# Softmax sums gathered in 32 rows per head group, int8 weight scale made in two other groups, and a new order at the switch from attention to experts

### Which function is being tuned?

```python
x = x + _L0_xattn_ref(_layernorm(x), ctx, itok, Wq, Wkv, Wo)          # 4 keys per token, softmax
x = x + _L0_ffn_ref(_layernorm(x), rhs)
x = x + _L1_xattn_ref(_layernorm(x), ctx, ctx, in_w, in_b, out_w, out_b)  # 128 keys, softmax
x = x + _L1_ffn_ref(_layernorm(x), w_switch, b_switch, w1, b1, w2, b2)

def _L0_ffn_ref(lhs, rhs):
    lhs_scale = _absmax_scale(lhs, (2,))
    rhs_scale = _absmax_scale(rhs, (0,))      # one scale for each column: max(|column|, 1e-12) / 127
    q_lhs = clip(round(lhs / lhs_scale), -127, 127)
    q_rhs = clip(round(rhs / rhs_scale), -127, 127)
    return (q_lhs @ q_rhs) * lhs_scale * rhs_scale

def _L1_ffn_ref(x, w_switch, b_switch, w1, b1, w2, b2):
    probs = softmax(x @ w_switch + b_switch)
    pmax, routes = probs.max(-1), probs.argmax(-1)
    oh = one_hot(routes)
    pos = (cumsum(oh, axis=0) * oh).sum(-1) - 1
    keep = pos < capacity                     # capacity = 256
    slot = where(keep, routes * capacity + pos, E * capacity)
    buf = zeros(E * capacity + 1, D).at[slot].set(x)
    h = relu(buf_e @ w1 + b1)
    y = h @ w2 + b2
    out = where(keep, y[slot], x)
    return out * (pmax / stop_gradient(pmax))
```

### Which lines change?

- Softmax sums: instead of 4 products of 512 columns per chunk m (4 heads), 16 products of 128 columns, with a window of ones_row as weights, put the sum of subtile j of chunk m in row 8m+j of its head group (and again in row 8m+j+4), so that the bank has 128 columns in use and the two reciprocals of a group take 64 columns each. The last group (LAST) keeps the old form. The store to inv_scratch takes 128 rows of 128 columns instead of 16 rows of 512, and the loads back read pieces of 512 columns.
- In layer 1 the store and loads of the inverse are issued ahead of the loads of x.
- The int8 weights' maxima move to pass 0; their transposes, scale and inverse go to the start of pass 1 and from o_bank to sum_bank.
- The last group's rows get a buffer of their own, the one from which the residual is read; order of work, waits and loads at the switch to the experts are new, and the slot rows are loaded before the last plain rows are stored.

```diff
@@ -46,7 +46,7 @@
     slots_dram = nc.dram_tensor("slots_scratch", [E * CAP, ROW], fp32, kind="Internal").ap()
-    inv_dram = nc.dram_tensor("inv_scratch", [2, HPC, KC * SUP], fp32, kind="Internal").ap()
+    inv_dram = nc.dram_tensor("inv_scratch", [2, HPC, KC, 2 * SUP], fp32, kind="Internal").ap()
     x_tiles = x.rearrange("(n p) d -> n p d", p=P)
@@ -91,7 +91,7 @@
         cT_lo = sb("cT_lo", [P, KC, SUP], f32r)
-        xb = sb("xb", [P, NSUB, D], fp32)
+        xb_rows = sb("xb", [P, NSUB, ROW], fp32)
         xs0 = sb("xs0", [P, NSUB, ROW], fp32)
@@ -100,6 +100,7 @@
         ones_sum = sb("ones_sum", [KEYS, KC, HD], fp32)
+        ones_row = sb("ones_row", [KEYS, 2 * HD], fp32)
         q_sets = sb("q_sets", [P, 2, SUP], bf16)
...
@@ -146,11 +148,11 @@
         w_stage = xs1[:, :, :].rearrange("p a b -> p (a b)")[:, 0:KC * D].rearrange("p (k n) -> p k n", k=KC)
-        bv_sb = rscale
         bo_sb = zrow[:, 0:D]
...
         wv_stage = (c_raw[:, 0:KC, :], xs0[:, :, 0:D])
-        ctxT_sb = xb[:, 0:2, :].rearrange("p a (c n) -> p (a c) n", c=2)
+        xb = xb_rows[:, :, 0:D]
+        ctxT_sb = xb_rows[:, :, :].rearrange("p a b -> p (a b)")[:, 0:KC * B * KEYS].rearrange("p (k n) -> p k n", k=KC)
@@ -176,6 +178,8 @@
+            if s == LAST:
+                return xb_rows
             return xs0 if s < NSUP or (s - NSUP) % 2 else xs1
@@ -194,9 +198,9 @@
         tok = mb("tok", [P, RT, ROW], fp32)
-        tokn = mb("tokn", [P, RT, ROW], fp32)
         b2_sb = mb("b2_sb", [P, D], fp32)
         y_sb = mb("y_sb", [P, RT, D], fp32)
+        tokn = mb("tokn", [P, RT, ROW], fp32)
         tok_id = mb("tok_id", [P, RT], u32)
@@ -262,13 +266,13 @@
             sem("r_slot"), sem("r_plain"))
-        plain_store, plain_late = sem("plain_store"), sem("plain_late")
-        slot_store = [sem("slot_store0"), sem("slot_store1")]
+        plain_store, plain_late, plain_end = sem("plain_store"), sem("plain_late"), sem("plain_end")
+        slot_store, slot_head = [sem("slot_store0"), sem("slot_store1")], sem("slot_head")
         w_load = [[sem(f"w{n}_load{r}") for r in range(NR)] for n in (1, 2)]
...
         tokn_load, tok_load, b2_load = sem("tokn_load"), sem("tok_load"), sem("b2_load")
-        e_xn, scattered, spread_done = sem("e_xn"), sem("scattered"), sem("spread_done")
+        e_xn, spread_done = sem("e_xn"), sem("spread_done")
         e_T, e_T_hi, e_T_lo = sem("e_T"), sem("e_T_hi"), sem("e_T_lo")
@@ -277,8 +281,9 @@
         PLAIN_ALL = 16 * NSUB * (NSUP - 2)
-        LATE_ALL = 16 * NSUB * 2
+        LATE_ALL = 16 * NSUB
         SLOTS_ALL = 16 * NT
+        SLOTS_HEAD = 16 * (NSUB - 1)
@@ -389,12 +394,14 @@
                 sp.wait_ge(inv_done, 2 * (s + 1))
-                load(inv_dram[s % 2, :, :].rearrange("g (m n) -> (g m) n", m=KC), inv[0:P:8, :], inv_store)
+                load(inv_dram[s % 2, :, :, :].rearrange("g m (r n) -> (g m r) n", r=2 * NSUB), inv[:, 0:P], inv_store)
                 sp.wait_ge(inv_store, 16 * (s + 1))
                 wait(sp, o_done, NSUB * s)
+                if s == 0:
+                    sp.wait_ge(rhs_T, 1)
                 for g in range(HPC):
-                    load(c_of(s)[0][head(g), :, :].rearrange("p m n -> p (m n)"),
-                         inv_dram[s % 2, g:g + 1, :].to_broadcast([HD, KC * SUP]), invb_load)
+                    load(c_of(s)[0][head(g), :, :],
+                         inv_dram[s % 2, g:g + 1, :, 0:SUP].to_broadcast([HD, KC, SUP]), invb_load)
@@ -403,12 +410,11 @@
                 sp.wait_ge(r_plain, n + 1)
-                load(out_tiles[n, :, :], xn_of(s)[:, j, :], plain_store if s < LAST - 1 else plain_late)
+                load(out_tiles[n, :, :], xn_of(s)[:, j, :], plain_store if s < LAST - 1 else plain_late if s < LAST else plain_end)
...
                 F, X, O, TT = i + 1, i + 2, i - 1, i - 2
-                inverse_first = real(O) and not (real(TT) and layer(TT) == 1)
-                if inverse_first:
+                if real(O):
                     inverse_rows(O)
@@ -431,8 +437,6 @@
                     load(bo_sb, bo1.to_broadcast([P, D]), ld_w["bo"])
-                if real(O) and not inverse_first:
-                    inverse_rows(O)
                 if i == 1:
@@ -456,31 +460,32 @@
             bias_rows(LAST - 1, NSUB - 1)
-            bias_rows(LAST, 0)
-            bias_rows(LAST, 1)
-            bias_rows(LAST, 2)
-            bias_rows(LAST, 3)
+            sp.wait_ge(q_done, KC * NS)
+            for u in range(NU // 2):
+                w1_load(0, u)
+            for j in range(NSUB):
+                bias_rows(LAST, j)
+            sp.wait_ge(c_mul, KC * NS)
+            for u in range(NU // 2, NU):
+                w1_load(0, u)
             for j in range(NSUB):
                 plain_rows(LAST - 2, j)
-            sp.wait_ge(q_done, KC * NS)
-            for u in range(NU):
-                if u == NU // 2:
-                    sp.wait_ge(c_mul, KC * NS)
-                w1_load(0, u)
-            for j in range(NSUB):
-                plain_rows(LAST - 1, j)
             sp.wait_ge(st_done, HPC * KC * NS)
...
             for j in range(NSUB):
+                plain_rows(LAST - 1, j)
+
+            sp.wait_ge(slot_store[0], SLOTS_ALL // 2)
+            sp.wait_ge(slot_store[1], SLOTS_ALL // 2 - SLOTS_HEAD)
+            sp.wait_ge(slot_head, SLOTS_HEAD)
+            rows_load(0)
+            for j in range(NSUB):
                 plain_rows(LAST, j)
-
-            sp.wait_ge(slot_store[0], SLOTS_ALL // 2)
-            sp.wait_ge(slot_store[1], SLOTS_ALL // 2)
             sp.wait_ge(plain_store, PLAIN_ALL)
             sp.wait_ge(plain_late, LATE_ALL)
-            rows_load(0)
+            sp.wait_ge(plain_end, LATE_ALL)
             expert(0, True, units=False)
@@ -559,7 +564,10 @@
             g_.memset(magic[:, 1:2], -MAGIC)
-            step(g_.memset(ones_sum[:, :, :], 0.0))
+            g_.memset(ones_sum[:, :, :], 0.0)
+            step(g_.memset(ones_row[:, :], 0.0))
+            g_.memset(ones_row[:, HD:HD + 1], 1.0)
+            g_.memset(ones_row[:, HD + NSUB:HD + NSUB + 1], 1.0)
             for m in range(KC):
@@ -612,7 +620,8 @@
                         slots_dram, bass.IndirectOffsetOnAxis(ap=slot[:, s % 2, j:j + 1], axis=0),
-                        xs_of(s)[:, j, :], None, bounds_check=E * CAP - 1, oob_is_err=False).then_inc(slot_store[s % 2], 16)
+                        xs_of(s)[:, j, :], None, bounds_check=E * CAP - 1, oob_is_err=False).then_inc(
+                            slot_head if s == LAST and j < NSUB - 1 else slot_store[s % 2], 16)
...
@@ -970,10 +979,10 @@
             w2_high(0, 0)
-            act.wait_ge(plain_store, PLAIN_ALL)
-            act.wait_ge(plain_late, LATE_ALL)
+            act.wait_ge(r_plain, NSUB * NSUP)
             act.wait_ge(slot_store[0], SLOTS_ALL // 2)
-            act.wait_ge(slot_store[1], SLOTS_ALL // 2)
+            act.wait_ge(slot_store[1], SLOTS_ALL // 2 - SLOTS_HEAD)
+            act.wait_ge(slot_head, SLOTS_HEAD)
             w1_high(0, 0)
@@ -1069,22 +1078,22 @@
                 dve.wait_ge(ld_w["rhs"], 16)
-                dve.wait_ge(k_done, 2 * KC)
-                v.tensor_reduce(xn[:, 0, :], w_stage.rearrange("p k n -> p n k"), AX.X, ALU.max,
+                v.tensor_reduce(c_full[:, 0, :], w_stage.rearrange("p k n -> p n k"), AX.X, ALU.max,
                                 apply_absolute_value=True).then_inc(rhs_amax, 1)
...
                 dve.wait_ge(rhs_T, 1)
-                v.tensor_reduce(amax[:, :], o_bank[:, :].rearrange("p (c k) -> p c k", c=KC), AX.X,
+                v.tensor_reduce(amax[:, :], sum_bank[:, :].rearrange("p (c k) -> p c k", c=KC), AX.X,
                                 ALU.max).then_inc(rhs_col, 1)
...
                 dve.wait_ge(rhs_row, 1)
-                step(v.tensor_scalar(rscale[:, :], o_bank[:, :], 1e-12, float(np.float32(1) / np.float32(127)),
+                step(v.tensor_scalar(rscale[:, :], sum_bank[:, :], 1e-12, float(np.float32(1) / np.float32(127)),
                                      ALU.max, ALU.mult))
...
             def rhs_inverse():
+                dve.wait_ge(k_done, 2 * KC)
                 step(v.reciprocal(xn[:, 1, :], rscale[:, :]))
@@ -1155,7 +1164,8 @@
-                half = slice(SUP // 2 * h, SUP // 2 * (h + 1))
+                n = SUP if s == LAST else P
+                half = slice(n // 2 * h, n // 2 * (h + 1))
                 if h == 0:
@@ -1190,11 +1200,10 @@
                     dve.wait_ge(xb_biased, NSUB * (s - NSUP) + j + 1)
-                    wait(dve, slot_store[s % 2], 16 * NSUB * ((s - NSUP) // 2))
+                    if s < LAST:
+                        wait(dve, slot_store[s % 2], 16 * NSUB * ((s - NSUP) // 2))
                     if s in (NSUP, NSUP + 1):
                         dve.wait_ge(x2_store[j], 16 * NSUP)
-                    if s == LAST:
-                        dve.wait_ge(r_plain, NSUB * (LAST - 1 - NSUP))
```

(100 more changed lines are left out.)

### Where does the old version spend its time?

The page is one execution under the profiler, slowest core; times in us unless marked ns, Lnnn a source line. Parts: engine busy times, 40 slices in busy tenths (PEclk is TensorE's granted clock), DMA queues, the critical chain, the costliest instruction groups (busy, mean ns, idle before and its releaser), DMA issues.

```text
span 1259.2 us, 23424 instructions
## 1 busy us (share of the span) xinstructions
PE 1154.3 (92%) x8848; PEld 853.0 (68%) x8864; DVE 899.3 (71%) x1548; ACT 677.0 (54%) x1037; POOL 296.9 (24%) x315
## 2 busy tenths in 40 slices
PE   6889899999999999899999998952999999999996
PEld 5655556656656556566667665541999999999995
DVE  5647987787788688889898987655565555665662
ACT  3344366566575675655655563522556465565561
POOL 6330323424420211421331323123010210210210
PEclk9799899999999999999999999985999999999999
DMA  9113034353341531333243323156737746845810
GB/s 312 42 35 110 26 120 116 113 161 94 100 146 36 160 110 43 114 99 114 87 139 116 96 61 112 35 184 233 264 101 276 263 151 236 290 161 200 309 39 17
DMA packets 84638, 170.59 MB, mean 135 GB/s; under 512 B 9140, under 2 KB 9780, under 8 KB 82625
## 3 DMA queue, kind: packets, MB, share of 16 engines
q1 hardware_dynamic: 80704, 161.15, 39.4%
q0 software_dynamic: 3840, 8.18, 1.8%
HBM read 139.63 MB, written 34.14 MB: 138 GB/s over the span
## 4 chain that ended last, share of the span: by engine, by line
PE 58%; DVE 25%; issue 6%; ACT 5%; DMA 4%; POOL 1%; SPq 0%; DVEq 0%; POOLq 0%; ACTq 0%
PE bank L297 14%; PE bank L298 13%; PE bank L299 13%; DVE negm L1102 9%; PE bank L1672 3%; DVE inv L1162 2%; DVE cT_lo L1181 2%; PE bank L1750 2%; PE bank L1698 2%; DVE xs L1198 2%; PE bank L1702 2%; DMA c_full<-inv_scratch 1%; ACT probs L692 1%; PE bank L1568 1%; PE bank L1580 1%
## 5 line engine op out<-in xcount | busy, mean ns | idle before, releaser
L692 ACT ACTIVATE probs<-bank 128x512 f32<-128x512 f32 x256 | 131.8, 604 | 73.5 <-PE bank L1679 73.5
L1102 DVE TENSOR_REDUCE negm<-bank 128x4 f32<-128x512 f32 x256 | 158.6, 683 | 12.4 <-PE bank L1635 10.8
L297 PE MATMUL bank<-tT_hi,w_hi 128*128 128x256 f32 x512 | 145.7, 285 | 2.0 <-DVE tT_lo L1494 2.0
L299 PE MATMUL bank<-tT_hi,w_lo 128*128 128x256 f32 x512 | 145.7, 285 | 0.0
L298 PE MATMUL bank<-tT_lo,w_hi 128*128 128x256 f32 x512 | 145.7, 284 | 0.0
L1488 DVE TENSOR_TENSOR w_lo<-w_raw,w_hi 128x2048 fp32r<-128x2048 f32 x32 | 73.3, 2290 | 71.6 <-ACT w_hi L949 71.6
L664 POOL DMA_INDIRECT out<-y_sb,tok_id x16 | 41.4, 2590 | 343.4 <-DVE y_sb L1520 341.0
L297 PE MATMUL bank<-xT_hi,wq_hi 128*128 128x512 f32 x256 | 108.1, 422 | 3.2 <-DVE qT_lo L1149 1.4
L949 ACT ACTIVATE w_hi<-w_raw 128x2048 fp32r<-128x2048 f32 x32 | 61.2, 1913 | 87.5 <-PE bank L299 84.3
L297 PE MATMUL bank<-wo_hi,cT_hi 128*128 128x512 f32 x240 | 102.2, 426 | 1.5 <-DVE xs L1198 1.5
L297 PEld LDWEIGHTS bank<-tT_hi,w_hi 128*128 128x128 f32 x512 | 99.0, 193 | 3.5 <-issue 2.3
(11 more groups left out here) (241 smaller groups left out, 2617.4 us busy)
## 6 DMA issues: line engine op xcount, KB each, us to landing
w_raw<-in_w SPq DMA_DIRECT2D x64, 1024.0 KB, 11.3
c_full<-inv_scratch SPq DMA_DIRECT2D x60, 256.0 KB, 4.5
xa<-in_x SPq DMA_DIRECT2D x32, 256.0 KB, 5.6
xb<-in_x SPq DMA_DIRECT2D x32, 256.0 KB, 2.8
x_scratch<-xs SPq DMA_DIRECT2D x32, 256.0 KB, 2.7
xa<-x_scratch SPq DMA_DIRECT2D x32, 256.0 KB, 5.2
xb<-x_scratch SPq DMA_DIRECT2D x32, 256.0 KB, 2.8
out<-xn SPq DMA_DIRECT2D x28, 256.0 KB
```

Source lines behind the costliest of these rows:

```text
L297: nc.tensor.matmul(out, a_hi, b_hi, start=start, stop=False)
L299: return nc.tensor.matmul(out, a_lo, b_hi, start=False, stop=stop)
L692: a.activation(probs[:, g, :], st_bank[g][:, :], ACT.Exp).then_inc(exp_done, 1)
L1102: v.tensor_reduce(negm[:, :, g, m], r_bank(m, g)[:, :].rearrange("p (j k) -> p j k", j=NSUB), AX.X, ALU.max, negate=True).then_inc(max_don ...
```

### What were the times without the change?

| what | value |
| --- | --- |
| median of 3 executions | 1263.28 us (1258.93 to 1263.33) |
| profiled execution | 1261.0 us, span 1259.2 us |
| PE busy | 1154.3 us (92%) |
| PE weight load busy | 853.0 us (68%) |
| VectorE (DVE) busy | 899.3 us (71%) |
| ScalarE (ACT) busy | 677.0 us (54%) |
| GpSimd (POOL) busy | 296.9 us (24%) |
| mean granted TensorE clock | 0.969 |
| DMA | 170.59 MB, mean 135 GB/s |

### Faster or slower?

The kernel now needs 1.0% less time.

| what | before | after |
| --- | --- | --- |
| median | 1263.28 us (1258.93 to 1264.63, 6 runs) | 1249.82 us (1245.75 to 1252.83, 6 runs) |
| ratio after/before | | 0.9896, 95% interval 0.9874 to 0.9919 |
| span of the profiled execution | 1259.2 us | 1251.0 us |
| VectorE busy | 899.3 us | 860.1 us |
| PE busy | 1154.3 us | 1161.1 us |

What follows compares the result with a forecast made beforehand. It took layer 0 to be bound by VectorE's path, layer 1 by TensorE, the switch by single steps. Gains of 13 + 2 + 4 + 15 = 34 us, less some for new waits, gave 1263.3 - 32 = 1231 us, range 1219 to 1246.

Steps and rivals of the forecast that it cites:

- The switch to the experts: Passage from attention to the experts: the last group's residual in place and earlier slot-row loads save 15 us together.
- the 11 and 4 us of the forecast: At the switch: 11 us from the residual no longer waiting for a scatter, 4 us from loading slot rows earlier.
- The int8 scale: First period, group 0 to 1: 54.3 us against 48.2 us, of which about 4 us was expected back.
- Short reciprocals in layer 0: Layer-0 groups, path through VectorE: reciprocals 2.5 us shorter, about 1.9 us less in seven groups, 13 us.
- Layer 1: Layer-1 groups: at most 1.0 us of TensorE slack less 0.6 us for the sums, 2 us less over six groups.
- The way to the other side: Softmax sums: sixteen short products overlap badly, 0.9 us more a chunk, 54 us, ending at 1283 us; chance of slower 0.03.
- the 0.6 us per group: Softmax sums on TensorE: 16 short products take 1.01 us a chunk against 0.86 us, 0.6 us more a group.

### Why was the prediction wrong?

The prediction had 1231 us (1219 to 1246); 1249.8 us was measured, ratio 0.9896 (0.9874 to 0.9919). The direction was right, the size was not: 13.5 us less by the medians where 32 us less were forecast. It summed four gains; two held and two failed. The main cause of the small gain has two parts of nearly the same size: a new order of VectorE's work in layer 1 made TensorE wait and lose its clock, which cost 8 to 9 us by the medians, and the shorter reciprocals gave layer 0 1.8 us instead of 13.

**The switch to the experts: 15 us forecast, 14.1 us measured.** From the last group's first reciprocal to the first expert product it took 73.5 us before and 59.4 us after. The last group's residual no longer waits for a scatter (9.38 us of idle VectorE before), and the plain store of 7.55 us has left the chain ahead of the load of the slot rows. This step held in its size; the runs that kept the kernel before and changed only the sums or only the order of layer 1 took 74.4 and 72.7 us here, so neither of those made it. How it divides into the 11 and 4 us of the forecast was not tested.

**The int8 scale: 4 us forecast, 4.9 us measured.** The period from group 0 to group 1 fell from 54.25 to 49.31 us, and stayed at 54.2 us in the two runs without this part of the change. This step held.

**Short reciprocals in layer 0: 13 us forecast, 1.8 us measured** from group 1 to group 9. This step failed. The prediction let the path of a layer-0 group run through VectorE's reciprocals. The pair did shrink as said, from 3.37 to 0.97 us a group, but the path did not run through it. The prediction read one pass, the last but one with int8 work, where TensorE was busy for 44.77 of 48.20 us, and took it for all. In an ordinary pass of layer 0 TensorE is busy for 2 us more. Busy time by stretch, before and then after:

```profile
207.53:255.98 48.45, 46.93 (x419) 29.93 (x420) 39.01 (x70) 30.20 (x51) 16.97 (x17) 1.00 0.43 136
```

```profile
202.56:251.00 48.44, 47.12 (x518) 32.57 (x517) 36.76 (x71) 30.09 (x51) 16.98 (x17) 1.00 0.43 139
```

VectorE had 2.25 us less work and the period stayed at 48.4 us. VectorE's waits for TensorE's int8 products tell where the time went, before and then after:

```profile
DVE xn L1232 <- PE bank L1750: 1.2, 2, 0.8
```

```profile
DVE xn L1241 <- PE bank L1765: 3.1, 2, 2.3
```

TensorE, for its part, waited 0.8 us a pass for VectorE's row maxima in both kernels. Even the pass that the prediction had read fell only from 48.18 to 47.96 us. With the sums in 16 short products and the short reciprocals put alone into the kernel before, groups 1 to 7 took 294.4 us against 294.2 us, and the kernel was 0.34% slower (ratio 1.0034, 1.0006 to 1.0063).

**Layer 1: 2 us less forecast, 11.7 us more measured.** This step failed too. The four passes that both route a group and load the next x went from 182.5 to 197.2 us, 14.6 us more; the last two periods gained 2.9 us. The prediction took 2 us off its whole sum for new waits and named none for VectorE's new order. In that order the four layer-norm statistics of x (x_stat, 2.46 us in this trace) stand directly ahead of the choice of the expert. TensorE reached the product that counts the choices and waited up to 2.5 us for them, in each of the four passes. Behind the wait the granted clock was at half, 1.2 GHz instead of 2.4, for about 3.4 us in two of the passes and 6.7 to 6.8 us in the other two. In one of these it lasted from 616.5 to 623.2 us, 6.7 us in which TensorE does the work of 3.35 us at full clock. The wait of 2.45 us and the 3.35 us lost are 5.8 us; the kernel before had 1.1 us of waits in that pass, which leaves 4.7 us, and the pass grew by 4.35 us.

Three runs show that this order is the cause. Put alone into the kernel before, the new order of queue and VectorE made that kernel 1.23% slower (1278.2 us against 1261.4 us), with the same wait and passes of 49.6 to 51.1 us. With that whole order taken back, the changed kernel took 1241.7 us, 8.1 us less than its 1249.8 us. And with x_stat alone moved behind the choice and the counts, it took 1240.8 us, 9 us less, with four passes of 186.6 us and the clock at full. Against the kernel before, these two are at 0.9828 (0.9788 to 0.9867) and 0.9833 (0.9813 to 0.9853), both clear of the changed kernel's interval. The 14.6 us of the trace are more than these 8 to 9 us because the profiled execution, at 1252.77 us, was 3 us slower than the median, and because each of the two other orders keeps waits of its own. What either of them still lacks to the 1231 us, about 10 us, is nearly what layer 0 did not give (13 forecast less 1.8).

With x_stat moved in this way the four passes still take 4.1 us more than the 182.5 us of before. TensorE's waits in them add up to 6.1 us, 3.9 us of them for the row maxima, and to 4.4 us in the kernel before, which is 1.7 us of it. The other 2.4 us are busy time of TensorE (180.4 us against 178.1), at full clock in both; of its groups the small score products grew, from 2.8 to 3.0 us a pass to 3.7 us, as some of them waited for banks that ScalarE frees. No order without these waits was tried.

**The short reciprocals and the new order hang together.** With the sums alone and the old queue order, the store of the inverse is issued right behind the loads of x and takes 4.3 instead of 2.1 us, so the loads back start 5.5 us after the first reciprocal as before, and the row maxima behind them came 1.0 to 1.8 us late for TensorE. The long reciprocals had given the loads of x time to drain. The store is also larger there, 64 KB instead of 32, but size alone does not make it slow: with the inverse put ahead of the loads of x the same 64 KB land in 1.5 us. Then the loads of x are issued later and land in 6.9 us at the median instead of 4.2. An estimate from the traces: the last of them, issued at 597.1 us, has landed by about 604 us, nearly 13 us after the group's first reciprocal (591.35 us), while with the short reciprocals and the early place of their statistics VectorE came to these 8.3 us after it (601.21 - 592.95 us in the run with the sums alone). So with the new queue order alone VectorE would have waited. No run tested that. The Trainium skill, "DMA: Bandwidth & Descriptors", section "Queues, rings and completion order", says that the DMAs one sequencer issues share its row of rings, whose descriptors are consumed in ring order; the 4.3 us against 2.1 us of the store agree with it.

With x_stat between the choice and the counts (1245.0 us), waits of 1.9 us went with a clock of 0.96 over each pass; with x_stat behind both, waits of 1.0 us went with full clock. Between them it is not settled: with the sums alone a wait of 1.6 us went with 0.93 and one of 1.8 us, a pass later, with 1.00. The Trainium skill, "TensorE: Matmul & The Clock Gate", section "What's actually happening", says that the array's clock is gated by how busy TensorE has lately been. The trace agrees, with 1.00 before the wait of 2.45 us and 0.50 behind it.

**The way to the other side** was that sixteen short products take 0.9 us longer than four long ones, 54 us in all. They do not (and 1231 us plus 54 would be 1285 us, not the 1283 that it gave). In the chain, 0.86 to 0.90 us per chunk stood before and 0.87 us after; the 0.6 us per group that the prediction charged for them was too high. Before, and after:

```profile
603.68 0.90 PE bank L1702 x8
```

```profile
624.63 0.87 PE bank L1716 x32
```

What stays open is why the half clock lasted 6.7 us in two of the four passes and 3.4 us in the other two behind waits of nearly the same length. The executions of the changed kernel spread from 1245.75 to 1252.83 us, with mean clocks of 0.973 and 0.966 at those ends, which fits waits that do not always cost the same.

### What carries over to other kernels?

Before pricing a shorter instruction, look in several periods whether the engine that bounds them waits for it; one period taken for all misled here, and a DMA on a shared queue gave the saving back besides. Price a changed order on a helper engine as carefully as its work: walk from each moved piece to the next result that the bounding engine needs, and to the one after that, since a moved piece makes its wait in the next place. Where TensorE is otherwise busy nearly all the time (44.6 of 45.6 us here), look at the granted clock behind each wait: one of 2.45 us cost 5.8 us, because the clock fell behind it. And where executions differ, say which one was profiled: here one trace gave the order's loss as 14.6 us and the medians of the runs gave 8 to 9 us.

### What was not expected of the hardware?

- Waits of 1.9 to 2.8 us in an otherwise full TensorE stream went with a fall of the granted clock, to 0.50 for about 3.4 us in some passes and 6.7 us in others; waits of 1.0 us did not, and between these a wait of 1.6 us did and two of 1.7 and 1.8 us did not.
- Sixteen products of 128 columns into four 32-column tiles of the array took 0.87 us, as did four of 512 columns (0.86 to 0.90 us), although the number of weight loads rose fourfold.
- A 64 KB store issued right behind 1 MB of loads on the same queue took 4.3 us, and 1.5 us when it went first; 32 KB issued 4.1 us after such loads had begun took 2.1 us.
